# Which pairs of the first edge stage are summed as split fp32r rows, and which as whole fp32 rows

## The chip, the cores and the metric

One Trainium2 chip, one of its cores. The time is the device time of the kernel in microseconds (us). A core has TensorE (PE, matrix products), VectorE (DVE), ScalarE (ACT), GpSimd (POOL) and SyncE (SP, which here only issues transfers); each runs its own list of instructions in order, and they wait for one another through semaphores.

## The reference, cut to what matters

Two graph layers over 2500 nodes and 40000 edges, sorted by target node. The change lies in the first layer, in the part over the edges:

```python
edge_input = concatenate([node_features[src], node_features[tgt], edge_features])   # 256 + 256 + 64
h = relu(edge_input @ W1 + b1)                                                      # 512 wide
messages = h @ W2 + b2
aggregated = segment_sum(messages, tgt, num_segments=2500)
...
x = layernorm(x + first_layer(x));  x = layernorm(x + second_layer(x))
```

All is float32. The kernel sums h over the edges of a target node first and multiplies by W2 afterwards, node by node.

## The kernel before, in words

Before the edge stage, the products of the node features with the two halves of W1 are made once for each node. The source half lies in a table in HBM (A_table), the target half (with b1) on the chip as two fp32r parts, a high and a low one (m.B).

The edge stage goes over steps of 128 edges, all of one tile of 128 target nodes. Two steps make a pair, eight pairs (PU) an iteration, and there are 22 iterations, so 176 pairs. fp32r is a 32-bit form that PE multiplies with less precision than fp32; where precision is wanted a number is split into a high and a low fp32r part, and both are multiplied. Work on a pair:

- SP loads the pair's edge data (meta_b, ef). DVE's prepare, once in an iteration, makes target and source indices for the next one (L621 to L625).
- POOL gathers the source rows from A_table into G by indirect transfers, one for each step (L604). G has eight slots (GR), so the slots of a pair serve again for the pair four later. The gather of the even step waits until the rows of the pair four before have been used up (wait_relu). Before every four pairs POOL copies their indices (L597).
- ACT makes the high part of the edge data of two pairs (high_of_edges, L708), DVE the low part (low_of_edges, L666, on partitions 64 to 127).
- DVE makes one-hot rows of the targets for two pairs (one_hots, L635), PE transposes them (turn, L728), ACT copies them out of PSUM (copy_turned, L687).
- PE makes the pre-activation (preact): edge part (L742) and target part (L744), 512 columns wide, into pz, which has room for two pairs.
- DVE adds the gathered rows (add_rows, L644) into G. ACT makes relu (relu). Of an even pair that is the high part hs (L698), and DVE then makes the low part (low_part, L652: max(G, 0) - high). Of an odd pair it is whole fp32 rows hf (L696), and there is no low part.
- PE sums the rows of a pair by a product with the one-hots (segsum) into pp. An even pair takes four fp32r products (L756), an odd pair two fp32 products, which the trace shows as two instructions each (L752). DVE adds the result to the node sums (accumulate, L662).

The order on each engine is written out by hand. run_skewed goes through the steps k of the iterations and calls on each engine, at step k, these functions on the pair that lies so many steps back:

```python
run_skewed(dve, [(one_hots, 0), (accumulate, 5), (add_rows, 2), (split_next, 0), (low_part, 3)])
run_skewed(act, [(copy_turned, 1), (relu, 3), (split_next, 0)])
run_skewed(pe, [(turn, 1), (preact, 2), (segsum, 4)])
```

one_hots and turn work at even pairs only, prepare comes at step 4 ahead of one_hots, and split_next is the low half of the edges on DVE (odd steps) and the high half on ACT (even steps). high_of_edges waits for the pre-activations of all pairs before the step's own, preact for the copied one-hots, for the edge split and for add_rows of two pairs before, segsum for the rows of its pair and for accumulate of two pairs before, relu for add_rows of its pair and segsum of two pairs before.

Of the kernel before, what the change touches and what calls it, by code (L numbers as in the profile page):

```python
# [5 lines left out]
F32 = mybir.dt.float32  # L6
# [3 lines left out]
F32R = mybir.dt.float32r  # L10
# [17 lines left out]
GROUPS = STEPS // GU  # L28
TSTEPS = STEPS + U
GR = 8  # L30
CE = 4
EP = E + 320
CNT = -(-E // P)
# [23 lines left out]
def wait_pair(eng, sem, it, k, ago=0):  # L57

    v = it * PU + (k + 1 - ago)
    if not isinstance(v, int) or v > 0:  # L60
        eng.wait_ge(sem, v)


def run_skewed(eng, stages):
# [216 lines left out]
def gnn_kernel(nc, x, xT, dst, dst_tiles, meta, ef_rows, efT, W1, b1, W2T, b2, W3, b3, W4, b4, WT, Wn, attn, out):  # L281
# [5 lines left out]
    with ExitStack() as whole:  # L287
        def sb(ctx, name, shape, dt=F32):
            return ctx.enter_context(nc.sbuf_tensor(name, shape, dt))
# [221 lines left out]
        with ExitStack() as ctx:  # L511
# [2 lines left out]
            ep = sb(ctx, "ep", [P, 2, CE * P], F32R)  # L514
            oh = sb(ctx, "oh0", [P, U, P], F32R)
            ohT = sb(ctx, "ohT0", [P, 8, P], F32R)
            hs = sb(ctx, "hs", [P, 2, 2, HID], F32R)
            hf = sb(ctx, "hf", [P, 2, HID])
            pt = psum(ctx, "pt", [P, 2, 4, P])
            pz = psum(ctx, "pz", [P, 4, HID])  # L520
# [3 lines left out]
            (ix_copied, gate, prepared, prep, oh_made, turned, ohT_made, z_made, z_summed, h_high, h_split, h_whole, p_made, p_added) = (  # L524
                sem(ctx, n) for n in ("ix_copied", "gate", "prepared", "prep", "oh_made", "turned", "ohT_made", "z_made",
                                      "z_summed", "h_high", "h_split", "h_whole", "p_made", "p_added"))

            def wait_relu(eng, it, k, ago=0):
                v = it * (PU // 2) + (k // 2 + 1 - ago // 2)
                if not isinstance(v, int) or v > 0:  # L530
                    eng.wait_ge((h_split, h_whole)[k % 2], v)

            def chunk_of(c):
                at = c * CE % U
# [2 lines left out]
            with nc.Block() as block:  # L537
# [48 lines left out]
                @block.gpsimd  # L586
                def _(pool):
                    def gather(it):
                        for half in range(2):
                            js = range(half * GR, (half + 1) * GR)  # L590
                            if half == 0:
                                pool.wait_ge(prepared, it + 1)
                            for j in js:
                                if not isinstance(it, int):
                                    pool.wait_ge(g_in[j % GR], (it * 2 - 1 + half) * 16)
                            pool.sem_inc(gate, 1)
                            pool.tensor_copy(ixr[:, js.start:js.stop], m.src_ix[:, bass.ds(it * U + js.start, GR)]).then_inc(ix_copied, 1)  # L597
                            pool.wait_ge(ix_copied, it * 2 + half + 1)
                            for j in js:
                                if j % 2 == 0:  # L600
                                    pool.sem_inc(gate, 1)
                                    wait_relu(pool, it, j // 2, ago=GR // 2)
                                    pool.sem_inc(gate, 1)
                                pool.indirect_dma_start(G[:, j % GR, :], None, A_dram,  # L604
                                                        bass.IndirectOffsetOnAxis(ap=ixr[:, j:j + 1], axis=0)
                                                        ).then_inc(g_in[j % GR], 16)

                    gather(0)
                    with pool.Fori(1, ITERS) as it:
                        gather(it)  # L610

                @block.vector
                def _(dve):
                    regs = [dve.alloc_register(f"nt_v{j}") for j in range(U)]

                    def prepare(it):

                        for k in range(PU):
                            dve.wait_ge(meta_in[k], (it + 1) * 16)
                        at = bass.ds(it * U, U)  # L620
                        dve.tensor_tensor(m.dl[:, at], meta_b[:, :, 1], m.ntb[:, at], ALU.subtract).then_inc(prep, 1)  # L621
                        dve.scalar_tensor_tensor(m.tab_ix[:, at], meta_b[:, :, 2], float(NP), meta_b[:, :, 0], ALU.mult, ALU.add
                                                 ).then_inc(prep, 1)
                        dve.tensor_copy(m.typ[:, at], meta_b[:, :, 2]).then_inc(prep, 1)
                        dve.tensor_copy(m.src_ix[:, at], meta_b[:, :, 0]).then_inc(prep, 1)  # L625
                        dve.wait_ge(prep, (it + 1) * 4)
                        dve.sem_inc(prepared, 1)

                    def one_hots(it, k):
                        if k == 4:  # L630
                            prepare(it + 1)
                        if k % 2:
                            return
                        wait_pair(dve, p_made, it, k, ago=PU - 1)
                        dve.tensor_tensor(oh[:, 2 * k:2 * k + 4, :], m.iota[:, :].unsqueeze(1).to_broadcast([P, 4, P]),  # L635
                                          m.dl[:, bass.ds(it * U + 2 * k, 4)].unsqueeze(2).to_broadcast([P, 4, P]),
                                          ALU.is_equal).then_inc(oh_made, 1)

                    def add_rows(it, k):
                        wait_pair(dve, z_made, it, k)  # L640
                        for j in (2 * k, 2 * k + 1):
                            dve.wait_ge(g_in[j % GR], (it * 2 + j // GR + 1) * 16)
                        at = 2 * k % GR
                        dve.tensor_tensor(G[:, at:at + 2, :], pz[:, k % 2 * 2:k % 2 * 2 + 2, :], G[:, at:at + 2, :], ALU.add  # L644
                                          ).then_inc(z_summed, 1)

                    def low_part(it, k):
                        if k % 2:
                            return
                        at = 2 * k % GR  # L650
                        dve.wait_ge(h_high, it * (PU // 2) + (k // 2 + 1))
                        dve.scalar_tensor_tensor(hs[:, 1, :, :], G[:, at:at + 2, :], 0.0, hs[:, 0, :, :],  # L652
                                                 ALU.max, ALU.subtract).then_inc(h_split, 1)

                    def accumulate(it, k):
                        if k == 0:
                            load_row(dve, regs, m.nt_i, it)
                        nt = dve.snap(regs[2 * k], min_val=0, max_val=NT - 1)
                        wait_pair(dve, p_made, it, k)
                        wait_pair(dve, p_added, it, k, ago=1)  # L660
                        a = m.agg[:, bass.ds(nt, 1), :].rearrange("p o n -> p (o n)")
                        dve.tensor_tensor(a, a, pp[:, k % 2, :], ALU.add).then_inc(p_added, 1)  # L662

                    def low_of_edges(it, c):
                        dve.wait_ge(e_high, it * (U // CE) + (c + 1))
                        dve.tensor_tensor(ep[ED:P, c % 2, :], chunk_of(c)[ED:P, :], ep[ED:P, c % 2, :], ALU.subtract  # L666
                                          ).then_inc(e_split, 1)

                    def split_next(it, k):
                        if k % 2:  # L670
                            low_of_edges(it, k // 2 + 1)

                    prepare(0)
                    low_of_edges(0, 0)
                    run_skewed(dve, [(one_hots, 0), (accumulate, 5), (add_rows, 2), (split_next, 0), (low_part, 3)])

                @block.scalar
                def _(act):
# [12 lines left out]
                    def relu(it, k):  # L691
                        at = 2 * k % GR
                        wait_pair(act, z_summed, it, k)
                        wait_pair(act, p_made, it, k, ago=2)
                        if k % 2:
                            nc.scalar.activation(hf[:, :, :], G[:, at:at + 2, :], ACT.Relu).then_inc(h_whole, 1)  # L696
                        else:
                            nc.scalar.activation(hs[:, 0, :, :], G[:, at:at + 2, :], ACT.Relu).then_inc(h_high, 1)  # L698

                    def high_of_edges(it, c):  # L700
                        for k in range(2 * c, 2 * c + 2):
# [16 lines left out]
                def _(pe):  # L718
# [26 lines left out]
                        last.then_inc(z_made, 1)  # L745

                    def segsum(it, k):
                        wait_relu(pe, it, k)
                        wait_pair(pe, p_added, it, k, ago=2)
                        for i in range(2):  # L750
                            if k % 2:
                                last = mm(pp[:, 1, :], oh[:, 2 * k + i, :].bitcast(F32), hf[:, i, :],  # L752
                                          start=(i == 0), stop=(i == 1))
                                continue
                            for w in range(2):
                                last = mm(pp[:, 0, :], oh[:, 2 * k + i, :], hs[:, w, i, :],  # L756
                                          start=(i + w == 0), stop=(i + w == 2))
                        last.then_inc(p_made, 1)

                    run_skewed(pe, [(turn, 1), (preact, 2), (segsum, 4)])  # L760
# [810 lines left out]
```

## Time and profile before

| what | value |
|---|---|
| median of 3 runs | 1767.76 us (1766.23 to 1767.79) |
| profiled execution, its own time | 1769.23 us |
| span of the profiled execution, first to last instruction | 1767.5 us |
| granted TensorE clock, mean over the span | 0.922 |
| share of the span busy: PE, DVE, ACT, POOL | 85%, 67%, 31%, 42% |
| the stage over the edges of the first layer | from about 110 to 785 us |

The share of busy time is a mean over stages with different limits. A matmul's end is modelled, as matmuls are pipelined, so the starts of successive instructions tell more of PE than the durations. In a row of the timeline stand the start, the duration, engine, line, operation, what is written and read, how many instructions of the kind follow one another, and in brackets how long the engine stood before it and what ended that.

### The profile page before, as it was taken

To read this page: it belongs to the slowest core of one execution; us is meant where nothing else is said; L and a number is where in the kernel's file an instruction comes from. 1 tells how busy PE (TensorE), PEld (TensorE's weight loads), DVE (VectorE), ACT (ScalarE), POOL (GpSimd) and SP (SyncE) were. 2 spreads that over 40 slices of the span, in tenths; PEclk is the share of its full clock that TensorE was granted. 3 is DMA by queue.
4 is the path that set the end of the run, shared out by engine and by line. 5 is a ranking of instruction groups with operands and counts; after the bars stand their busy time and mean duration, and the time that the engine had idled before them with its cause. 6 is when DMAs were issued, how large, how long until landed. Compare 5 with 4: busy or idle time off the path is not lost. (4 is left out here: it accounts for less than half of the span.)

```text
span 1767.5 us, 32314 instructions
## 1 busy us (share of the span) xinstructions
PE 1493.6 (85%) x8350; PEld 995.5 (56%) x8351; DVE 1190.7 (67%) x2477; ACT 542.0 (31%) x1468; POOL 735.9 (42%) x788
## 2 busy tenths in 40 slices
PE   2979999999999999979999699947877777777771
PEld 1446666666666666644656688835555555555551
DVE  5358888888888888882434322247778777787778
ACT  0334444444444444430221122222222222222210
POOL 2025555555555555520000100047666666766620
PEclk9999999999999999999999699967788898988876
DMA  3246666666666666666000044433333333333441
GB/s 122 93 126 175 172 175 173 178 177 171 174 172 177 173 179 170 170 163 217 1 1 1 6 142 148 148 111 101 89 93 88 83 86 89 92 84 87 85 44 58
DMA packets 156186, 211.78 MB, mean 120 GB/s; under 512 B 65444, under 2 KB 116840, under 8 KB 155368
## 3 DMA queue, kind: packets, MB, share of 16 engines
q0 software_dynamic: 45056, 139.90, 30.3%
q1 hardware_dynamic: 107672, 64.97, 12.6%
q10 hardware_dynamic: 3408, 6.29, 0.9%
q8 instruction: 26, 0.43, 0.1%
q14 instruction: 24, 0.20, 0.0%
HBM read 181.66 MB, written 29.43 MB: 119 GB/s over the span
## 5 line engine op out<-in xcount | busy, mean ns | idle before, releaser
L604 POOL DMA_INDIRECT G<-A_table,ixr x352 | 345.9, 983 | 306.6 <-DVE hs L652 220.1
L1180 POOL DMA_INDIRECT G<-L_table,ixr x352 | 353.3, 1004 | 169.6 <-issue 95.8
L1418 PE MATMUL pw<-G,ohf 128*128 128x264 f32 x704 | 277.7, 498 | 79.3 <-DVE G L1229 55.6
L644 DVE TENSOR_TENSOR G<-pz,G 128x1024 f32<-128x1024 f32 x176 | 214.8, 1221 | 56.4 <-PE pz L744 56.4
L742 PE MATMUL pz<-w1e,ep 128*128 128x512 f32 x704 | 233.9, 413 | 14.1 <-ACT ohT L687 3.7
L744 PE MATMUL pz<-B,ohT 128*128 x704 | 219.3, 393 | 0.0
L1418 PEld LDWEIGHTS pw<-G,ohf 128*128 128x128 f32 x704 | 131.7, 230 | 111.6 <-issue 57.1
L742 PEld LDWEIGHTS pz<-w1e,ep 128*128 128x128 f32 x704 | 119.3, 189 | 99.1 <-DVE G L644 62.4
L752 PE MATMUL pp<-hf,oh 128*128 128x512 f32 x352 | 165.2, 592 | 0.0
L708 ACT ACTIVATE ep<-ef 128x512 fp32r<-128x512 f32 x89 | 55.9, 629 | 353.1 <-PE pz L744 351.0
L1084 PE MATMUL pr<-wt,xTs 128*128 128x264 f32 x640 | 149.0, 392 | 1.2 <-DVEq L1035 1.2
L744 PEld LDWEIGHTS pz<-B,ohT 128*128 128x128 f32 x704 | 132.7, 189 | 29.9
L652 DVE SCALAR_TENSOR_TENSOR hs<-G,hs 128x1024 fp32r<-128x1024 f32 x88 | 107.9, 1226 | 57.3 <-ACT hs L698 57.3
L1084 PEld LDWEIGHTS pr<-wt,xTs 128*128 128x128 f32 x640 | 121.6, 192 | 21.5 <-DVEq L1035 1.3
L1229 DVE TENSOR_TENSOR G<-G 128x512 f32<-128x512 f32 x176 | 120.7, 687 | 0.8
L662 DVE TENSOR_TENSOR agg<-agg,pp 128x512 f32 x176 | 119.3, 678 | 1.8 <-PE pp L752 1.0
L1245 DVE TENSOR_TENSOR agg<-agg,pw 128x264 f32 x176 | 75.0, 426 | 55.2 <-PE pw L1418 53.6
L1215 DVE TENSOR_SCALAR oh<-iota_b,dl 128x128 bf16<-128x128 bf16 x352 | 89.6, 262 | 33.3 <-issue 27.8
L756 PE MATMUL pp<-hs,oh 128*128 128x512 f32 x352 | 105.5, 421 | 6.6 <-DVE hs L652 0.7
L1391 PE MATMUL pt<-ident_b,oh 128*128 128x128 bf16 x352 | 84.5, 247 | 29.5 <-DVE oh L1215 28.0
L1406 PEld LDWEIGHTS psd<-sdt,ohT 128*128 128x128 bf16 x1056 | 77.3, 117 | 55.3 <-issue 38.7
L1406 PE MATMUL psd<-sdt,ohT 128*128 x1056 | 89.5, 223 | 15.7 <-issue 14.7
(202 smaller groups left out, 2088.0 us busy)
## 6 DMA issues: line engine op xcount, KB each, us to landing
ef<-in_efT SPq DMA_DIRECT2D x178, 128.0 KB, 2.9
L_table<-row SPq DMA_DIRECT2D x20, 1056.0 KB, 4.6
G<-A_table,ixr POOLq DMA_INDIRECT x352, 3.7
G<-L_table,ixr POOLq DMA_INDIRECT x352, 2.8
A_table<-Ab ACTq DMA_DIRECT2D x20, 256.0 KB, 2.0
meta_b<-in_meta SPq DMA_DIRECT2D x184, 4.0 KB, 2.7
xT<-in_xT SPq DMA_DIRECT2D x1, 2560.0 KB, 9.2
xTs<-in_xT SPq DMA_DIRECT2D x1, 2560.0 KB, 15.3
```

The lines of the kernel that those rows point to most:

```text
L604: pool.indirect_dma_start(G[:, j % GR, :], None, A_dram, bass.IndirectOffsetOnAxis(ap=ixr[:, j:j + 1], axis=0)).then_inc(g_in[j % GR], 16)
L644: dve.tensor_tensor(G[:, at:at + 2, :], pz[:, k % 2 * 2:k % 2 * 2 + 2, :], G[:, at:at + 2, :], ALU.add).then_inc(z_summed, 1)
L652: dve.scalar_tensor_tensor(hs[:, 1, :, :], G[:, at:at + 2, :], 0.0, hs[:, 0, :, :], ALU.max, ALU.subtract).then_inc(h_split, 1)
L662: dve.tensor_tensor(a, a, pp[:, k % 2, :], ALU.add).then_inc(p_added, 1)
L742: mm(z, ep[:, j // CE % 2, j % CE * P:(j % CE + 1) * P], m.w1e[:, w, :], start=(w == 0), stop=False)
L744: last = mm(z, ohT[:, j % 8, :], Bn[:, w, :], start=False, stop=(w == 1))
L752: last = mm(pp[:, 1, :], oh[:, 2 * k + i, :].bitcast(F32), hf[:, i, :], start=(i == 0), stop=(i == 1))
L1084: last = mm(pr[:, n % 6, 0:ROW], m.xTs[:, c, t * P:(t + 1) * P], wt[:, c, r * ROW:(r + 1) * ROW], start=(c == 0), stop=(c == 1))
L1180: pool.indirect_dma_start(G[:, b, j, :], None, T_dram, bass.IndirectOffsetOnAxis(ap=ixr[:, b, j:j + 1], axis=0)).then_inc(g_in[b][j], 16)
L1229: dve.tensor_tensor(Gv[:, :, 0:HD], Gv[:, :, 0:HD], Gv[:, :, HD:HD + 1].to_broadcast([P, CH * H, HD]), ALU.mult).then_inc(s["messages"], 1)
L1406: last = mm(psd[:, j, :], ohT[:, b, j, :], tab[:, q, :], start=(q == 0), stop=(q == 2))
L1418: last = mm(pw[:, j // 2 % 2, 0:ROW], ohf[:, 1 - b, j, :], G[:, 1 - b, j, :], start=(j % 2 == 0), stop=(j % 2 == 1))
```

## The change

In every iteration only pairs 3 and 7 (WHOLE) are summed whole in fp32; pairs 1 and 5 become split like the even ones, with relu into the high part, a low part on DVE and four fp32r products. The split rows get a second buffer (hb, by the parity of the pair) in place of the one of hs. The waits for a pair's rows count split and whole pairs by themselves (wait_rows).

```diff
+WHOLE = (3, 7)
...
+def wait_rows(eng, split, whole, it, k, ago=0):
+
+    it, k = it + (k - ago) // PU, (k - ago) % PU
+    of = [j for j in range(PU) if (j in WHOLE) == (k in WHOLE)]
+    v = it * len(of) + (of.index(k) + 1)
+    if not isinstance(v, int) or v > 0:
+        eng.wait_ge(whole if k in WHOLE else split, v)
...
-            hs = sb(ctx, "hs", [P, 2, 2, HID], F32R)
+            hb = sb(ctx, "hb", [P, 2, 2, 2, HID], F32R)
...
-                                    wait_relu(pool, it, j // 2, ago=GR // 2)
+                                    wait_rows(pool, h_split, h_whole, it, j // 2, ago=GR // 2)
...
                     def low_part(it, k):
-                        if k % 2:
+                        if k in WHOLE:
                             return
                         at = 2 * k % GR
-                        dve.wait_ge(h_high, it * (PU // 2) + (k // 2 + 1))
-                        dve.scalar_tensor_tensor(hs[:, 1, :, :], G[:, at:at + 2, :], 0.0, hs[:, 0, :, :],
+                        wait_rows(dve, h_high, None, it, k)
+                        dve.scalar_tensor_tensor(hb[:, k % 2, 1, :, :], G[:, at:at + 2, :], 0.0, hb[:, k % 2, 0, :, :],
                                                  ALU.max, ALU.subtract).then_inc(h_split, 1)
...
-                        if k % 2:
+                        if k in WHOLE:
                             nc.scalar.activation(hf[:, :, :], G[:, at:at + 2, :], ACT.Relu).then_inc(h_whole, 1)
                         else:
-                            nc.scalar.activation(hs[:, 0, :, :], G[:, at:at + 2, :], ACT.Relu).then_inc(h_high, 1)
+                            nc.scalar.activation(hb[:, k % 2, 0, :, :], G[:, at:at + 2, :], ACT.Relu).then_inc(h_high, 1)
...
                     def segsum(it, k):
-                        wait_relu(pe, it, k)
+                        wait_rows(pe, h_split, h_whole, it, k)
                         wait_pair(pe, p_added, it, k, ago=2)
                         for i in range(2):
-                            if k % 2:
-                                last = mm(pp[:, 1, :], oh[:, 2 * k + i, :].bitcast(F32), hf[:, i, :],
+                            if k in WHOLE:
+                                last = mm(pp[:, k % 2, :], oh[:, 2 * k + i, :].bitcast(F32), hf[:, i, :],
                                           start=(i == 0), stop=(i == 1))
-                                continue
-                            for w in range(2):
-                                last = mm(pp[:, 0, :], oh[:, 2 * k + i, :], hs[:, w, i, :],
-                                          start=(i + w == 0), stop=(i + w == 2))
+                            else:
+                                for w in range(2):
+                                    last = mm(pp[:, k % 2, :], oh[:, 2 * k + i, :], hb[:, k % 2, w, i, :],
+                                              start=(i + w == 0), stop=(i + w == 2))
                         last.then_inc(p_made, 1)
```

## Rows read from the trace of the kernel before

**Rows 1.** Busy time by engine, the first edge stage (us; instructions in parentheses).

```profile
100.00:785.00 685.00, 653.29 (x2481) 419.98 (x2480) 553.64 (x720) 316.72 (x974) 355.49 (x396) 1.00 0.64 169
```

**Rows 2.** Waits of the same stage: total, times, longest.

```profile
ACT ep L708 <- PE pz L744: 351.0, 87, 6.2
```

**Rows 3.** Timeline, PE, one period of two pairs.

```profile
415.60 1.88 PE L752 MATMUL pp<-hf,oh 128*128 128x512 f32 x4
417.60 0.70 PE L742 MATMUL pz<-w1e,ep 128*128 128x512 f32 x2
...
419.72 1.21 PE L756 MATMUL pp<-hs,oh 128*128 128x512 f32 x4
420.76 0.60 PE L728 MATMUL pt<-ident,oh 128*128 128x128 f32 x4
```

**Rows 4.** Timeline, ACT, the same period.

```profile
415.80 0.63 ACT L708 ACTIVATE ep<-ef 128x512 fp32r<-128x512 f32 x1 [3.95 <-PE pz L744]
416.33 0.26 ACT L687 ACTIVATE ohT<-pt 128x128 fp32r<-128x128 f32 x1
...
417.24 0.22 ACT L687 ACTIVATION_READ_ACCUMULATOR ohT<-pt  x1
417.33 1.07 ACT L698 ACTIVATE hs<-G 128x1024 fp32r<-128x1024 f32 x1
```

**Rows 5.** Timeline, DVE, end of the period before and the same period.

```profile
412.68 0.68 DVE L662 TENSOR_TENSOR agg<-agg,pp 128x512 f32 x1
413.27 1.22 DVE L644 TENSOR_TENSOR G<-pz,G 128x1024 f32<-128x1024 f32 x1
414.41 0.68 DVE L662 TENSOR_TENSOR agg<-agg,pp 128x512 f32 x1
...
417.05 0.69 DVE L666 TENSOR_TENSOR ep<-ef,ep 64x512 fp32r<-64x512 f32 x1
418.44 1.23 DVE L652 SCALAR_TENSOR_TENSOR hs<-G,hs 128x1024 fp32r<-128x1024 f32 x1 [0.69 <-ACT hs L698]
419.58 0.69 DVE L635 TENSOR_TENSOR oh<-iota,dl 128x512 fp32r<-128x512 f32 x1
```

**Rows 6.** Timeline, DVE, the period with preparation and the start of the next.

```profile
423.25 1.22 DVE L644 TENSOR_TENSOR G<-pz,G 128x1024 f32<-128x1024 f32 x1 [0.66 <-PE pz L744]
...
427.04 0.17 DVE L621 TENSOR_TENSOR dl<-meta_b,ntb 128x16 int32 x1
...
430.15 0.68 DVE L662 TENSOR_TENSOR agg<-agg,pp 128x512 f32 x1
431.10 1.22 DVE L644 TENSOR_TENSOR G<-pz,G 128x1024 f32<-128x1024 f32 x1 [0.28 <-PE pz L744]
...
433.74 1.23 DVE L652 SCALAR_TENSOR_TENSOR hs<-G,hs 128x1024 fp32r<-128x1024 f32 x1 [0.69 <-ACT hs L698]
```

**Rows 7.** Timeline, ACT and PE, the first iteration of the stage.

```profile
120.80 0.63 ACT L708 ACTIVATE ep<-ef 128x512 fp32r<-128x512 f32 x1 [6.20 <-PE pz L744]
...
122.60 0.70 PE L742 MATMUL pz<-w1e,ep 128*128 128x512 f32 x2 [1.92 <-ACT ohT L687]
```

**Rows 8.** Timeline, DVE, before the first pair.

```profile
110.83 0.69 DVE L666 TENSOR_TENSOR ep<-ef,ep 64x512 fp32r<-64x512 f32 x1 [0.16 <-DVE src_ix L625]
111.55 0.69 DVE L635 TENSOR_TENSOR oh<-iota,dl 128x512 fp32r<-128x512 f32 x1
```

**Rows 9.** Timeline, POOL, the same periods; last, landing times of line 604's gathers.

```profile
414.21 0.95 POOL L604 DMA_INDIRECT G<-A_table,ixr  x1 [0.30 <-issue]
...
416.72 0.95 POOL L604 DMA_INDIRECT G<-A_table,ixr  x1 [0.30 <-issue]
420.45 0.94 POOL L604 DMA_INDIRECT G<-A_table,ixr  x1 [2.79 <-DVE hs L652]
...
427.91 1.43 POOL L604 DMA_INDIRECT G<-A_table,ixr  x1 [2.56 <-DVE hs L652]
...
DMA to landing us min/median/max: 3.3/3.7/4.3
```

More of the change, by code:

```diff
@@ L526, in gnn_kernel @@
                                       "z_summed", "h_high", "h_split", "h_whole", "p_made", "p_added"))
[L528 to L531, printed above, removed]
             def chunk_of(c):
```

## The prediction

> **What bounds the kernel now.** I read the busy times of the stage that the change touches, then who waits there, and last its instructions in order of time, engine by engine. By busy time PE is the bound: 653.3 us of the 685 us between 100 and 785 us, with VectorE (DVE) at 553.6 and ACT at 316.7 [rows 1]. That would make 44 cheaper segment sums worth much. But a busy PE is modelled, and the waits tell another story: ACT, with half its time free, waits 351 us in 87 portions, all of it for PE's pre-activations in front of the edge split [rows 2]. The reader should see from it that the engines pass work round in a ring, so that a busy share says little.
>
> One period in time shows the ring. Pairs are numbered within an iteration: the four small preparation instructions on DVE at 427.04 stand in step 4 [rows 6], so that the add_rows at 423.25, in step 3, is pair 1's, and the one at 413.27, in step 0, pair 6's [rows 5]. Call T the end of an odd pair's pre-activation; T = 415.80 is pair 7's. From there [rows 3, 4, 5]:
>
> ACT splits the edge chunk (415.80), for which it had to wait for that pair. 0.53 later it copies four turned one-hots (416.33), 1.00 later it runs relu of the even pair 6 (417.33). DVE takes that pair's low part 1.11 later (418.44). PE sums pair 6 as soon as that is done, 1.28 later (419.72). 1.04 later it turns the next one-hots (420.76) and goes on to the pre-activation of pair 1, whose end, 2.49 later, is the next T (423.25 [rows 6]). 0.53 + 1.00 + 1.11 + 1.28 + 1.04 + 2.49 = 7.45 us: the whole period.
>
> The unsplit segment sum (415.60 to 417.60) is not in this ring. It fills PE's time while ACT copies the one-hots. The pre-activation of pair 0 at 417.60 stands behind it on PE, but needs those copies as well, and the last of them is read out at 417.24 + 0.22 = 417.46. Which of the two holds it is seen at the start of the stage, where no segment sum stands there yet [rows 7]: ACT split its chunk at 120.80, and PE, idle for 1.92 us, waited for ohT and began at 122.60. That is T + 1.80, and so is 417.60. Without the long sum PE would not have started earlier.
>
> **The change part by part.** In each of the 22 iterations pairs 1 and 5 go from unsplit to split; 3 and 7 stay. That is 44 of 176 pairs.
>
> *PE.* An unsplit sum holds PE for 2.00 us (415.60 to 417.60), a split one for 1.04 (419.72 to 420.76) [rows 3]. The difference, 0.96 for each converted pair, is 44 x 0.96 = 42 us. The very sum at 415.60 is pair 5's: split, it would end about 1 us sooner, and PE would stand until T + 1.80. I value the 42 us at nothing, since ACT's copies cover them. Without that cover they would be a gain (first rival).
>
> *ACT.* The relu of a converted pair writes the split rows instead of the whole ones, in the same size. Even and odd split rows have a buffer each, and relu still waits for the segment sum of two pairs before. No wait comes or goes: nothing.
>
> *DVE.* Pairs 1 and 5 gain a low part, behind add_rows of the even pair after them and ahead of an accumulate and add_rows of the next odd pair. An instruction behind a low part starts 1.14 us after it (418.44 to 419.58) [rows 5]; by so much those two move.
>
> In the period without preparation [rows 5], the accumulate at 414.41 moves to 415.55. The add_rows behind an accumulate comes 0.59 later (412.68 to 413.27), at 416.14. Before, it waited for T = 415.80; now it is 0.34 late. Behind it stand the low half of the edges and then the low part of the even pair, which is in the ring and starts at T + 2.64 because of relu (418.44). DVE is free for it earlier: the edges follow add_rows by 1.25 (415.80 to 417.05), and an instruction behind them comes 0.72 later (110.83 to 111.55) [rows 8], so 1.97 after add_rows. add_rows may thus be 2.64 - 1.97 = 0.67 late before the ring feels it, and 0.34 stays hidden.
>
> In the period with preparation [rows 6], the preparation has eaten part of DVE's free time. The accumulate at 430.15 moves to 431.29 and add_rows to 431.88, where T = 431.10: 0.78 late. The low half of the edges comes at 433.13, and DVE is free for the low part of pair 2 at 433.85 or 433.86 instead of 433.74. The ring loses 0.12 us. PE has no reserve behind it, since it already waits for this low part.
>
> The 0.72 is my choice between ends. Other neighbours overlap (0.59 above); with such a step the low part would start at 433.72, and nothing is lost. At the other end neither the low part nor the accumulate overlaps with what follows: 1.25 instead of 1.14, as behind the add_rows of 415.80, and the accumulate's own 0.68 instead of 0.59, so 0.12 + 0.11 + 0.09 = 0.32. I take 0.12, since the 0.72 row is of the same edge instruction. The Trainium skill (VectorE: DVE Perf Modes, section "Two Vector instructions with no wait between them") states that an instruction whose input begins in another group of 32 partitions than that of the one before is held until all earlier ones have finished; the edge instruction works on partitions 64 to 127, the low part on all. By that rule 0.12 is lost, as by the row; without it, nothing.
>
> The first iteration has room, as its ring is not closed yet (the 1.92 us above). 21 remain: 21 x 0.12 = 2.5 us. At the drain the insertion happens once with less behind it. I bound that by 0 and one insertion, 1.14, and take 0.3.
>
> *GpSimd and the queues.* The gather for the pair four later reuses the slots of a converted pair. It waits now for the low part on DVE instead of relu on ACT, and the gathers of the next two pairs queue behind it. With preparation that low part runs from 430.15 to 431.38. GpSimd starts 0.78 after such a release (418.44 + 1.23 to 420.45) [rows 5, 9], so the two gathers at 432.16 and 1.25 later (the step that follows from a gather's 0.95 and the 0.30 of idle) at 433.41. Landing takes 3.7 us, 4.3 at most [rows 9]; from the start or the end of the instruction that is 437.1 to 438.7. Its rows are wanted one period after T, at 431.10 + 7.45 = 438.55, and may be 0.67 later. The gathers behind wait for the low part of pair 2 as before. Without preparation the gathers start at 416.42 and 417.67 and land by 422.9, wanted at 423.25. Hidden, then. SP's loads of edge chunks wait for the edge split, 0.8 us later at most, and are wanted most of an iteration (four periods, 30 us) on: hidden.
>
> *Sum:* 2.5 + 0.3 = +2.8 us. The profiled execution took 1769.23 us, with a span of 1767.5, so 1772.0 on its terms. It is 1.5 us above the median of the three times; against the median it is 1767.76 + 2.8 = 1770.5. The two ends of the lateness and of the drain give 0 to 21 x 0.32 + 1.1 = +7.8 us.
>
> **Rivals.**
> *PE is the bound after all.* Then the 42 us go and the time is about 1725. For it speaks PE's 653 busy us of 685; against it the row at 122.60, where PE had stood free and began at the same T + 1.80. DVE would allow it, with 553.6 + 44 x 1.23 = 608 us of 685.
>
> *The gather holds the new low part (the slower side).* DVE and GpSimd do get in each other's way: a gather that began under a one-hot compare took 1.43 us (427.91) instead of 0.95 [rows 9]. The new low part would stand at 414.41, 0.20 after the start of a gather that ends at 415.16. If a running gather held it to its end, it would be 0.75 late and add_rows 0.34 + 0.75 = 1.09, past the point of 0.67 from which it decides: 0.42 lost in each of 22 periods, 9 us. Added to the forecast that is about 1780. With the same hold in the 21 periods with preparation, where nothing is left to hide it, 21 x 0.75 = 16 us more, about 1795. Against it: the edge instruction at 417.05, with both inputs in SBUF, began under the gather of 416.72 and took its plain 0.69 [rows 5, 9]. The Trainium skill (SBUF — State Buffer, section "Who interferes with whom") states that a VectorE instruction with two SBUF inputs contends with a GpSimd one that reads SBUF, and that the one which is first keeps the shared interface for its whole length. The trace agrees for the gather that came second (1.43), not for the one that was already running.
>
> *The gather lands late.* Lengthened by 0.48, as that of 427.91 was, the second gather of pair 1's slots lands by 438.7 + 0.48 = 439.2 at the latest; it may land by 438.55 + 0.12 + 0.67 = 439.3. If it were 0.5 us beyond, 22 x 0.5 = 11 us more: about 1782.
>
> **How the numbers follow.** A change of under 0.2% (3.5 us) can hardly be told from none here. The ring with a small delay on DVE has 0.80: 0.54 for a result within 0.2%, 0.26 for one above it (a lateness over 0.15 in 21 iterations). The gather holding the low part has 0.06, the gather landing late 0.08, PE as the bound 0.06. So faster 0.06, same 0.54, slower 0.40. The range is 1766.5 to 1780: it leaves out the fast rival and most of the two slow ones, takes in the ends of the lateness, and allows one microsecond below for the scatter of the three times.
>
> **What would show it.** PE's busy time in the stage about 40 us less, and PE idle in front of L742 in half of the periods until T + 1.80; a period of still 7.45 us; DVE's wait for PE ahead of add_rows gone in half of the periods; the low part of pair 2 starting 2.76 after T instead of 2.64. The prediction is wrong if a period without preparation changes its length, if PE starts the pre-activation before T + 1.80, or if a DVE row names a gather's DMA as what it waited for.

## The result, and the profile after

The changed kernel takes 1770.52 us (median of 15 runs, 1767.75 to 1772.47), the kernel before, in as many runs, 1766.65. The ratio is 1.0019, with a 95% interval of [1.0011, 1.0027]: 1.9 to 4.8 us slower, 3.4 in the middle (the medians lie 3.9 apart). Forecast was +2.8 us, 1770.5. The profiled execution took 1769.39 us, with a span of 1767.6; its later stages, which the change doesn't touch, took 978.7 us there and 982.7 in the profile of before, so the comparison goes by the stage.

Busy times of the stage, and one short stretch at its drain, in a view of its own (columns as in [rows 1], with the granted clock third from the end):

```profile
100.00:785.00 685.00, 627.56 (x2476) 416.14 (x2475) 598.45 (x760) 316.81 (x974) 368.49 (x396) 0.99 0.63 169
...
783.00:786.00 3.00, 2.85 (x6) 1.96 (x7) 1.39 (x3) 0.06 (x1) 0.00 (x0) 0.57 0.00 0
```

PE has 25.7 us less than in [rows 1], DVE 44.8 more, and the period stays, as the rows further down show: 25.7 us less of PE work brought nothing. The waits of the stage:

```profile
ACT ep L713 <- PE pz L749: 353.4, 87, 6.2
...
DVE G L649 <- PE pz L749: 32.9, 44, 4.7
PE pz L747 <- ACT ohT L692: 23.5, 45, 1.9
```

ACT waits for PE as long as in [rows 2]. The second line answers to the following one of the kernel before; the wait of the third line comes to 3.7 us in 4 waits there:

```profile
DVE G L644 <- PE pz L744: 56.4, 89, 4.7
```

DVE's wait ahead of add_rows is gone in half of the periods (89 times to 44), and PE now openly waits for ACT's copies 45 times. In order of time, first the period without preparation. ACT's edge split marks T = 416.62:

```profile
416.62 0.63 ACT L713 ACTIVATE ep<-ef 128x512 fp32r<-128x512 f32 x1 [3.95 <-PE pz L749]
...
424.06 0.63 ACT L713 ACTIVATE ep<-ef 128x512 fp32r<-128x512 f32 x1 [3.88 <-PE pz L749]
```

```profile
415.23 1.22 DVE L657 SCALAR_TENSOR_TENSOR hb<-G,hb 128x1024 fp32r<-128x1024 f32 x1
416.36 0.68 DVE L667 TENSOR_TENSOR agg<-agg,pp 128x512 f32 x1
416.95 1.22 DVE L649 TENSOR_TENSOR G<-pz,G 128x1024 f32<-128x1024 f32 x1
418.20 0.69 DVE L671 TENSOR_TENSOR ep<-ef,ep 64x512 fp32r<-64x512 f32 x1
419.26 1.23 DVE L657 SCALAR_TENSOR_TENSOR hb<-G,hb 128x1024 fp32r<-128x1024 f32 x1 [0.36 <-ACT hb L703]
```

```profile
416.57 1.19 PE L761 MATMUL pp<-hb,oh 128*128 128x512 f32 x4
418.42 0.70 PE L747 MATMUL pz<-w1e,ep 128*128 128x512 f32 x2 [0.66 <-ACT ohT L692]
```

The new low part (415.23) puts add_rows 0.33 us after T, and DVE still stands 0.36 us before the low part of the even pair, which starts at T + 2.64 as in [rows 5]. PE is done early with the now split sum and begins the pre-activation at T + 1.80 as before. The next T is 424.06, 7.44 us on, against 7.45 before. Now the period with preparation, T = 431.89:

```profile
431.89 0.63 ACT L713 ACTIVATE ep<-ef 128x512 fp32r<-128x512 f32 x1 [4.29 <-PE pz L749]
...
439.47 0.63 ACT L713 ACTIVATE ep<-ef 128x512 fp32r<-128x512 f32 x1 [4.02 <-PE pz L749]
```

```profile
432.69 1.22 DVE L649 TENSOR_TENSOR G<-pz,G 128x1024 f32<-128x1024 f32 x1
433.94 0.69 DVE L671 TENSOR_TENSOR ep<-ef,ep 64x512 fp32r<-64x512 f32 x1
434.67 1.23 DVE L657 SCALAR_TENSOR_TENSOR hb<-G,hb 128x1024 fp32r<-128x1024 f32 x1
```

add_rows is 0.80 late, the edges follow by 1.25, the low part by 0.73, and no wait stands in front of it: it starts at T + 2.78. That is the loss: the next T comes 7.58 us on, and before it came 7.44 on (431.10 to 438.54). By the preparations of iterations 1 and 21, twenty iterations apart, and the first instruction of the next stage, before and after:

```profile
154.77 0.17 DVE L621 TENSOR_TENSOR dl<-meta_b,ntb 128x16 int32 x1
759.74 0.17 DVE L621 TENSOR_TENSOR dl<-meta_b,ntb 128x16 int32 x1
784.79 0.06 DVE L928 MEMSET eps<- 128x1 f32 x1 [0.36 <-PEq L537]
```

```profile
154.56 0.17 DVE L626 TENSOR_TENSOR dl<-meta_b,ntb 128x16 int32 x1
761.87 0.17 DVE L626 TENSOR_TENSOR dl<-meta_b,ntb 128x16 int32 x1
788.89 0.06 DVE L933 MEMSET eps<- 128x1 f32 x1 [0.36 <-PEq L542]
```

An iteration takes 604.97 / 20 = 30.25 us before and 607.31 / 20 = 30.37 after, so 0.12 more; the drain takes 25.05 and 27.02.

The drain is the time from the last preparation to the first instruction of the next stage. Most of the 1.97 us that it is longer is not the insertion of the low part. The last two sums on PE after, and below them those of before:

```profile
783.15 1.86 PE L761 MATMUL pp<-hb,oh 128*128 128x512 f32 x4 [1.67 <-DVE hb L657]
784.81 2.89 PE L757 MATMUL pp<-hf,oh 128*128 128x512 f32 x4
```

```profile
780.67 1.21 PE L756 MATMUL pp<-hs,oh 128*128 128x512 f32 x4 [0.73 <-DVE hs L652]
781.72 1.88 PE L752 MATMUL pp<-hf,oh 128*128 128x512 f32 x4
```

From the last preparation to the first of them it is 21.28 against 20.93, 0.35 more; the remaining 1.62 come from there on, where the same instructions take 1.86 for 1.21 and 2.89 for 1.88. The granted clock was 0.57 in that stretch, so for most of it at the lower of its two levels, 1.2 GHz (the other is 2.4), after PE had stood 1.67 us.

### The profile page after: what moved, and what is told of

Same layout as the page of the kernel before. It is cut to its first block and busy times, and to the rows that moved or that the text cites. A ratio compares the mean times of both kernels' runs of the same rounds, so it can differ in the third digit from the quotient of the medians.

```text
span 1767.6 us, 32673 instructions
## 1 busy us (share of the span) xinstructions
PE 1466.1 (83%) x8350; PEld 991.8 (56%) x8351; DVE 1238.4 (70%) x2521; ACT 542.0 (31%) x1468; POOL 747.3 (42%) x788
## 5 line engine op out<-in xcount | busy, mean ns | idle before, releaser
L609 POOL DMA_INDIRECT G<-A_table,ixr x352 | 358.4, 1018 | 296.0 <-DVE hb L657 223.0
L1423 PE MATMUL pw<-G,ohf 128*128 128x264 f32 x704 | 272.5, 491 | 80.0 <-DVE G L1234 59.2
L657 DVE SCALAR_TENSOR_TENSOR hb<-G,hb 128x1024 fp32r<-128x1024 f32 x132 | 161.6, 1224 | 35.5 <-ACT hb L703 34.8
L761 PE MATMUL pp<-hb,oh 128*128 128x512 f32 x528 | 158.2, 421 | 18.0 <-DVE hb L657 12.2
L761 PEld LDWEIGHTS pp<-hb,oh 128*128 128x128 f32 x528 | 89.1, 188 | 85.0 <-DVE hb L657 53.0
L703 ACT ACTIVATE hb<-G 128x1024 fp32r<-128x1024 f32 x132 | 136.2, 1073 | 2.1 <-DVE G L649 2.1
```

The costliest lines, as they stand in the source:

```text
L609: pool.indirect_dma_start(G[:, j % GR, :], None, A_dram, bass.IndirectOffsetOnAxis(ap=ixr[:, j:j + 1], axis=0)).then_inc(g_in[j % GR], 16)
L657: dve.scalar_tensor_tensor(hb[:, k % 2, 1, :, :], G[:, at:at + 2, :], 0.0, hb[:, k % 2, 0, :, :], ALU.max, ALU.subtract).then_inc(h_split, 1)
L703: nc.scalar.activation(hb[:, k % 2, 0, :, :], G[:, at:at + 2, :], ACT.Relu).then_inc(h_high, 1)
L761: last = mm(pp[:, k % 2, :], oh[:, 2 * k + i, :], hb[:, k % 2, w, i, :], start=(i + w == 0), stop=(i + w == 2))
L1423: last = mm(pw[:, j // 2 % 2, 0:ROW], ohf[:, 1 - b, j, :], G[:, 1 - b, j, :], start=(j % 2 == 0), stop=(j % 2 == 1))
```

## The experiments

All ratios are to the kernel before, run on the same chip. Iterations and drains are worked out as above.

**One converted pair at a time.**

```diff
-WHOLE = (3, 7)
+WHOLE = (1, 3, 7)     # only pair 5 converted
...
+WHOLE = (3, 5, 7)     # only pair 1 converted
```

> Only pair 5 of each iteration is converted; 1, 3 and 7 stay whole. An iteration is the distance of two preparations on DVE, 30.25 us before and 30.36 after the change; the drain is the time from the last preparation to the first instruction of the next stage on DVE, 25.05 us before and 27.02 after. Ring theory: the low part of pair 5 stands in a period without preparation and is hidden, so iterations of 30.25 us, a drain as after the change (about 27), and a time about 2 us above the kernel before. Rival that PE is the bound: 0.96 us less in each iteration, 29.3, about 21 us faster.

> Only pair 1 of each iteration is converted; 3, 5 and 7 stay whole. Ring theory: its low part stands behind the preparation, so iterations of 30.36 us as after the change, but a drain as before (about 25), and a time 2.4 us above the kernel before. Rival that PE is the bound: 29.3 us and 21 us faster. Rival that the loss belongs to any converted pair (gathers, waits) and not to this place: half of 0.11 in each iteration, 30.30.

Pair 5 alone: 1767.16 us, ratio 1.0004 [0.9995, 1.0012]. Pair 1 alone: 1771.17 us, 1.0027 [1.0016, 1.0038].

```profile
155.00 0.17 DVE L626 TENSOR_TENSOR dl<-meta_b,ntb 128x16 int32 x1
760.02 0.17 DVE L626 TENSOR_TENSOR dl<-meta_b,ntb 128x16 int32 x1
785.27 0.06 DVE L933 MEMSET eps<- 128x1 f32 x1 [0.36 <-PEq L542]
```

```profile
155.50 0.17 DVE L626 TENSOR_TENSOR dl<-meta_b,ntb 128x16 int32 x1
762.52 0.17 DVE L626 TENSOR_TENSOR dl<-meta_b,ntb 128x16 int32 x1
```

The first three lines are of pair 5 alone: iterations of 605.02 / 20 = 30.25, a drain of 25.25. The others are of pair 1 alone: 607.02 / 20 = 30.35, a drain of 25.11 (the next stage begins at 787.63). The loss in the iterations belongs to pair 1, whose low part follows the preparation. That PE is the bound falls with both. The expected drain of 27 did not come with pair 5: it is 0.2 longer than before, near the 0.3 that was taken for the insertion. PE stood 1.66 us ahead of the second-last sum there too, and the sums took their plain 1.20 and 1.88.

The total of pair 5 alone is 0.5 us above the kernel before and not about 2, as that drain did not come. The total of pair 1 alone missed: 4.5 us between the medians (2.8 to 6.7 by the interval), forecast 2.4. In its profile the next stage begins only 2.8 us later than before. What makes up the rest is open; the stages behind, which no run here edits, took 978.7 to 984.6 us in the three profiles of before, after and pair 1.

**The preparation moved to step 2.**

```diff
-                        if k == 4:
+                        if k == 2:
                             prepare(it + 1)
```

> The change, with the preparation of the next iteration moved on DVE from step 4 to step 2, where no new low part follows. Ring theory: preparation and insertion no longer meet, so add_rows is at most 0.34 late and the iterations are 30.25 us again; what is left is the drain, about 2 us above the kernel before. Rival that the 0.11 comes from the converted pairs wherever they stand: 30.36 us stay.

1772.21 us, 1.0036 [1.0024, 1.0048].

```profile
120.12 0.18 DVE L626 TENSOR_TENSOR dl<-meta_b,ntb 128x16 f32<-128x16 int32 x1 [7.23 <-DMA meta_b<-in_meta]
```

The iterations are (758.27 - 153.27) / 20 = 30.25 us, as the ring theory said: the 0.12 is the meeting of preparation and insertion. The total was missed, 5.5 us above the kernel before in place of about 2. In the first iteration the preparation now waits 7.23 us for its metadata, once, and the next one comes 33.15 us behind it (153.27) and not 30.25. The next stage begins at 790.97, 6.2 later than before.

**All pairs split.**

```diff
-WHOLE = (3, 7)
+WHOLE = ()
```

> All pairs are split, also 3 and 7, which adds two more low parts in an iteration in periods without preparation. Ring theory: both are hidden as that of pair 5 is, add_rows being about 0.4 late where 0.67 is allowed, so iterations of 30.36 us, and with a drain of about 27 a time 3 to 5 us above the kernel before. Rival that PE is the bound: 4 x 0.96 less in each iteration, 26.4, about 84 us faster. Rival that DVE becomes the bound: its instructions end to end are about 29.5 us in an iteration, so it would show as more than 30.36 only if more than 0.67 of lateness gathers; then 30.5 to 31.4 us, 6 to 25 us slower.

1770.05 us, 1.0024 [1.0013, 1.0035]; iterations (762.20 - 155.04) / 20 = 30.36 by the preparations' starts. Two more low parts in each iteration cost nothing, and two more cheap sums bring nothing. The drain is 25.38 and not the expected 27.

**The ring opened.** Four buffers for the split edge chunk, so that ACT waits for the chunk four before and not two before.

```diff
-ep = sb(ctx, "ep", [P, 2, CE * P], F32R)
+ep = sb(ctx, "ep", [P, U // CE, CE * P], F32R)
...
-                            act.wait_ge(z_made, it * PU + (c - 1) * 2)
+                            act.wait_ge(z_made, it * PU + (c - 3) * 2)
```

> The kernel before the change, with four buffers instead of two for the split edge chunk, so that ACT need not wait for the pre-activation of the odd pair before it splits edges and copies one-hots. Ring theory: the ring is opened, PE's own steps remain (0.36 + 1.93 + 2.00 + 1.92 + 1.04 = 7.25 us a period, a little less if the unsplit sum then takes under 2.00), so iterations of 28.3 to 29.3 us and a time 20 to 40 us under the kernel before. Rival that the ring is not what sets the period (PE is, with its waits elsewhere): iterations stay at 30.25.

> The changed kernel with the same four buffers. Ring theory: the cover over the cheaper segment sums is gone, so the change is worth something now: PE's steps of four pairs are 14.5 - 0.96 = 13.5, DVE's end to end 13.6 to 14.0 with the preparation, so iterations of 27.2 to 28.0 us, 15 to 35 us faster than the kernel before with four buffers, 45 to 70 us faster than the kernel before. Rival that the cheaper sums are worth nothing anyway (gathers or DVE bind): no faster than the kernel before with four buffers.

Without conversion 1716.13 us, 0.9713 [0.9697, 0.9729]; with it 1737.22 us, 0.9835 [0.9819, 0.9852]. The ring was the bound: opening it takes 51 us off, more than the 20 to 40 expected, as PE's own steps turned out shorter (6.79 us a period below, not 7.25). But the second expectation fell: with the cover gone, the cheaper sums don't pay, the conversion costs 21 us. PE and DVE without conversion, one period:

```profile
406.10 1.88 PE L752 MATMUL pp<-hf,oh 128*128 128x512 f32 x4
...
409.67 1.09 PE L756 MATMUL pp<-hs,oh 128*128 128x512 f32 x4
410.60 0.60 PE L728 MATMUL pt<-ident,oh 128*128 128x128 f32 x4
...
412.89 1.88 PE L752 MATMUL pp<-hf,oh 128*128 128x512 f32 x4
```

```profile
413.09 1.22 DVE L644 TENSOR_TENSOR G<-pz,G 128x1024 f32<-128x1024 f32 x1 [0.66 <-PE pz L744]
```

PE runs without a gap, 6.79 us a period (406.10 to 412.89), and DVE waits for it. Between 180 and 680 us PE waits for another engine only 19 times, 3.9 us together, DVE 71 times for PE, 40.9 us. With conversion, on both engines:

```profile
417.09 1.21 PE L761 MATMUL pp<-hb,oh 128*128 128x512 f32 x4 [0.35 <-DVE hb L657]
...
420.80 1.19 PE L761 MATMUL pp<-hb,oh 128*128 128x512 f32 x4 [0.65 <-DVE hb L657]
```

```profile
415.82 1.21 DVE L657 SCALAR_TENSOR_TENSOR hb<-G,hb 128x1024 fp32r<-128x1024 f32 x1
416.95 0.68 DVE L667 TENSOR_TENSOR agg<-agg,pp 128x512 f32 x1
417.55 1.22 DVE L649 TENSOR_TENSOR G<-pz,G 128x1024 f32<-128x1024 f32 x1
418.80 0.69 DVE L671 TENSOR_TENSOR ep<-ef,ep 64x512 fp32r<-64x512 f32 x1
419.52 1.23 DVE L657 SCALAR_TENSOR_TENSOR hb<-G,hb 128x1024 fp32r<-128x1024 f32 x1
...
424.31 1.22 DVE L649 TENSOR_TENSOR G<-pz,G 128x1024 f32<-128x1024 f32 x1 [0.65 <-PE pz L749]
```

Where a low part is added (415.82) DVE has no gap and PE waits for it twice, 0.35 and 0.65 us; in the other periods (424.31) DVE still waits 0.65 us for PE. Between 180 and 680 us PE stands 18.3 us for low parts in 36 waits, and DVE 20.8 us for pre-activations in 32. Each engine sets about half of the periods. That neither can use the other's slack, because the pre-activations have room for two pairs only, is argued; no run gave them more room.

**All pairs whole**, with two buffers for the whole rows.

```diff
-WHOLE = (3, 7)
+WHOLE = (0, 1, 2, 3, 4, 5, 6, 7)
...
-hf = sb(ctx, "hf", [P, 2, HID])
+hf = sb(ctx, "hf", [P, 2, 2, HID])
```

> The opposite of the change: all pairs, the even ones too, are summed whole in fp32, with two buffers for whole rows and no low part at all. Ring theory: the low part leaves the ring, PE's own steps take over: 0.36 + 1.93 + 2.00 + 1.92 + 2.00 = 8.2 us a period, iterations of about 32.8 to 33.2 us, 56 to 65 us slower than before. Rival that DVE is what counts: 4 low parts of 1.14 us less in each iteration, so 25 to 100 us faster.

1797.92 us, 1.0175 [1.0158, 1.0192]: slower, as said, but by 31 us instead of 56 to 65.

```profile
401.48 1.88 PE L757 MATMUL pp<-hf,oh 128*128 128x512 f32 x4
403.20 0.60 PE L733 MATMUL pt<-ident,oh 128*128 128x128 f32 x4
...
405.47 1.88 PE L757 MATMUL pp<-hf,oh 128*128 128x512 f32 x4
407.47 0.70 PE L747 MATMUL pz<-w1e,ep 128*128 128x512 f32 x2
```

An unsplit sum takes 1.72 us where nothing is waited for (401.48 to 403.20), and 2.00 only where the pre-activation behind it waits for ACT's copies. The expectation counted 2.00 for every sum. Nor is PE alone the bound: that wait of 0.28 stands in each period, as the pre-activation at 407.47 again begins 1.80 us after the edge split (405.67).

**All pairs split, ring opened.**

> All pairs split and four buffers for the split edge chunk. Ring theory: PE would need 26.4 - 0.8 us at the least, DVE end to end about 29.5 us in an iteration, so DVE is the bound: iterations of 29.3 to 29.8 us, 10 to 20 us faster than the kernel before and 30 to 50 slower than the changed kernel with four buffers. Rival that PE still binds: faster than the changed kernel with four buffers by up to 40 us.

1750.87 us, 0.9909 [0.9893, 0.9926]. DVE binds: between 180 and 680 us it waits for no other engine, and PE stands for its low parts 68 times, 42.1 us together. It is 13.7 us slower than the half-converted kernel with the ring open, less than the 30 to 50 expected, since that one was slower than expected.

**The preparation in DVE's gap.** It goes into step 7, ahead of add_rows of pair 5, where DVE waits for PE anyway.

```diff
-                        if k == 4:
-                            prepare(it + 1)
...
                     def add_rows(it, k):
+                        if k == 5:
+                            prepare(it + 1)
                         wait_pair(dve, z_made, it, k)
```

> The change, with the preparation moved on DVE into the place where it waits for PE in every iteration, ahead of add_rows of pair 5 in step 7 (0.65 us of waiting there), with metadata long loaded. Ring theory: the 0.12 lost in each iteration is gone, and so is the 0.40 by which the period with preparation is longer in both kernels (7.85 against 7.45), so iterations of about 29.85 us and a time about 8 us under the kernel before. Rival that the converted pairs cost 0.11 an iteration wherever the preparation stands: 29.96.

> The kernel before the change with the same place for the preparation. Ring theory: iterations of 29.85 us as in the changed kernel with that place, about 8 us under the kernel before, so that the change by itself is worth nothing either way but for 0.24 at the drain. Rival that the change costs 0.11 an iteration anyway: 0.11 less than the changed kernel's iteration; rival that the preparation's place doesn't matter: 30.25.

With the change 1760.7 us, 0.9964 [0.9953, 0.9975]; without it 1758.8 us, 0.9953 [0.9939, 0.9967]. The preparations with the change:

```profile
165.00 0.17 DVE L626 TENSOR_TENSOR dl<-meta_b,ntb 128x16 int32 x1
761.86 0.17 DVE L626 TENSOR_TENSOR dl<-meta_b,ntb 128x16 int32 x1
```

That is 596.86 / 20 = 29.84 us; without the change it is (761.01 - 164.30) / 20 = 29.84: with the preparation in the gap the change costs nothing in the iterations, and it brings nothing. Both kernels gain about what was expected (8 us), 6.4 and 8.3.

**Both edits together.**

> Four buffers for the split edge chunk, no conversion, and the preparation ahead of add_rows of pair 5. PE goes through without a wait there except 0.2 behind the preparation and its restart, so iterations of 27.3 to 27.5 us instead of 27.76, 6 to 10 us faster than with four buffers alone, about 1708. If the preparation then pushes add_rows into PE's way instead, 27.76 as before.

> The changed kernel with four buffers and the preparation ahead of add_rows of pair 5. Theory: with the ring open, the periods with a new low part are bound by DVE and the others by PE, so the work moved from PE to DVE is a loss; the preparation no longer lies in a period bound by DVE, so iterations of about 28.1 us instead of 28.87, 15 us faster than with four buffers alone, but still 10 to 18 us slower than the unconverted kernel with the same edits. Rival that the preparation alone makes the change lose: equal to it.

Without conversion 1708.59 us, 0.9673 [0.966, 0.9686], the fastest of all; with it 1723.48 us, 0.9752 [0.9738, 0.9765], 14.9 us slower, both as expected. Iterations take 27.33 and 28.08 us (from 516.26 to 652.93, five, and from 530.69 to 643.02, four). Near the end of the fastest, add_rows waits four times for a gather, up to 2.08 us. Whether the gathers would bind next was not tried.

## Why the prediction was right or wrong

**The ring** was read rightly: its period stayed after the change (7.44 us where no preparation stands), and opening it at ACT's wait for the pre-activations took 51 us off.

**The sum** met the measured median to a tenth, and this is partly luck. The 2.8 us were added to 1767.76, the median of three times; of fifteen it is 1766.65, 1.1 less, and the medians differ by 1.1 us more than was forecast. The iterations and the insertion account for 2.5 + 0.2 to 0.3; what makes up the rest, some 1 us and within the interval, is open.

**PE's cheaper sums worth nothing here**: right, with PE's start at T + 1.80 in both kernels. Their size was wrong. The 2.00 us read for an unsplit sum held some 0.28 of the very wait for ACT's copies by which the argument went; free of it, it is 1.72. The forecast that PE's busy time falls by about 40 us missed with it: at 1.72 - 1.04 for each of 44 pairs it comes to 30, and it fell by 25.7. What makes up the other 4 is open.

**"Without that cover they would be a gain (first rival)"** failed. With the ring open the conversion costs 15 to 21 us (14.9 with the preparation moved as well, so the preparation explains only a part). The rival's check, that DVE has 608 us of work for 685, was a mean over the stage; in the periods that get a low part DVE has no gap left (415.82 to 420.66 with the ring open). That a lag of one period isn't made up in the next, since the pre-activations have room for two pairs only, is argued and not tried.

**DVE's lateness**: right, term by term. add_rows 0.33 and 0.80 late (forecast 0.34 and 0.78), the low part behind the edges after 0.73 (0.72), 0.12 us lost in each iteration (0.12); with the preparation elsewhere the loss is gone. The trace agrees with the Trainium skill's rule on held instructions (VectorE: DVE Perf Modes, section "Two Vector instructions with no wait between them"): the low part starts 0.73 after an edge instruction that takes 0.69.

**The drain**: 0.3 was forecast; 0.2 is seen with pair 5 alone, 0.33 with all pairs split. In the profile after it was 1.97, of which 1.62 came with the lower clock; this term the prediction did not have. How often it comes is open: of the kernel after one execution was profiled, and in the runs with pair 5 alone, with the preparation at step 2 and with all pairs split the clock stayed at 1.00 there.

**The gather holding the low part**: it did not. The low part of 415.23 began under a gather and took its plain 1.22.

```profile
415.03 0.95 POOL L609 DMA_INDIRECT G<-A_table,ixr  x1 [0.30 <-issue]
```

**The gather landing late** was taken as hidden, and a DVE row that names a gather's DMA was listed as a sign that the prediction is wrong. Two rows after do, and none before: 1.3 us together, one of them 1.16 us.

```profile
531.07 1.23 DVE L649 TENSOR_TENSOR G<-pz,G 128x1024 f32<-128x1024 f32 x1 [1.16 <-DMA G<-A_table,ixr]
```

So "hidden" is not true of every period. It cost little: the iteration with this wait took 30.44 us, the others 30.24 to 30.44.

## What to carry to other kernels

An engine that is busy 95% of a stage need not bind it: follow one period from hand to hand, and if the times from start to start add up to the period over several engines, only what stands in that ring counts. A start-to-start time next to a wait contains the wait, so take an instruction's price where nothing is waited for. Moving work from one engine to another must be checked in the very period that gets it, not by the sums over the stage: here one period with DVE full was followed by one with DVE waiting, and the two did not even out.

## What was not expected of the hardware

POOL and DVE disturb each other only in some pairings. In the profile after, between 150 and 700 us, the 54 gathers that began under DVE's edge or one-hot instruction, with both inputs in SBUF (the chip's memory beside the engines), took 1.23 to 1.45 us instead of 0.95. The 197 that began under add_rows or accumulate, which read one input from PSUM, took 0.94 to 0.97. The other way round, 68 low parts that began under a running gather took their plain 1.21 to 1.23; two in which a gather began within 0.04 us of their start took 1.27 and 1.29.

At the drain of one execution PE's granted clock was 0.57 after it had stood 1.67 us; with pair 5 alone, with the preparation at step 2 and with all pairs split PE stood 1.65 to 1.66 us at the same place and the clock stayed at 1.00. What decides it was not found.
